# Projections of q, k and v from fp16 high and low parts, and rows sent straight from their buffer, in an attention and expert kernel on one core

## The chip, the core and the metric

The kernel runs on one core of a Trainium2 chip. Engines: PE (TensorE, matmuls), DVE (VectorE), ACT (ScalarE), POOL (GpSimd) and SP (SyncE, which here only issues DMAs). They run side by side and are ordered by semaphores alone. The metric is the device time of one execution in microseconds; the times are medians of runs. The profile comes from one execution of its own.

## The reference

```python
def _L0_attn_ref(target, w_qkv, w_proj, b_proj, ln_gamma, ln_beta):   # target [32, 256, 128]
    qkv = target @ w_qkv                      # then split, 16 heads of 8
    scores = einsum('bhqd,bhkd->bhqk', q, k) / sqrt(8)      # causal mask
    out = einsum('bhqk,bhkd->bhqd', softmax(scores), v)
    x = out @ w_proj + b_proj + target
    return (x - mu) * rsqrt(var + EPS) * ln_gamma + ln_beta
def _L0_ffn_ref(x, Wr, W1, b1, W2, b2):       # 8 experts, hidden 512, the best 2 of each row
    probs = softmax(einsum('bsd,ed->bse', x, Wr));  topv, topi = top_k(probs, 2)
    # out = sum over experts of combine_e * (gelu(x @ W1_e + b1_e) @ W2_e + b2_e)
xn = _layernorm(x)
x = x + _L0_attn_ref(xn, ...) + _L0_ffn_ref(xn, ...)
```

All arrays are fp32. There are 32 sequences of 256 rows, 8192 rows in all.

## The kernel before

It has four parts. In the **prologue** the rows are loaded (`x_all`), normalised (`xn_all`), transposed (`xnT_all`) and given to the router; DVE then finds each row's two experts (`picks`, behind step 0 of the attention) and the place of each of its two copies in a list sorted by expert (`places`, behind step 1), and packs the expert numbers of the 72 tiles of the list into words (`packed_i`) that PE and ACT later read as registers.

The **attention** is a software pipeline over 32 sequences with 36 steps; each step works on several sequences in different stages: PROJECT (q and k, `qk`), MAXIMA (row maxima `m0` to `m11`, and `v`), SOFT (scores `s0` to `s5` in two wide PSUM buffers, ACT's exponential, POOL's causal mask, values `o0`), FINISH (values `o1`, transposes `oT0`, `oT1`, normalised output `onT`, projection `proj`), LAST (second layernorm on DVE, with the residual). The table `USES` gives one order of these uses for all engines:

```python
("maxA", "m0"), ("maxB", "m1"), ("misc", "qk"), ("head", "o1"), ("maxA", "m2"), ("maxB", "m3"),
("misc", "v"), ("maxA", "m4"), ("wide0", "s0"), ("maxB", "m5"), ("wide1", "s1"), ("misc", "oT0"),
("maxA", "m6"), ("maxB", "m7"), ("wide0", "s2"), ("misc", "oT1"), ("maxA", "m8"), ("maxB", "m9"),
("head", "onT"), ("wide1", "s3"), ("maxA", "m10"), ("wide0", "s4"), ("maxB", "m11"), ("head", "o0"),
("misc", "shift"), ("wide1", "s5"), ("head", "proj")
```

Each use has a PSUM buffer (`maxA`, `maxB`, `head`, `misc`, `wide0`, `wide1`); PE counts it filled, its reader counts it emptied. Scores and maxima are products of fp16 high and low parts of q and k; the projection of q, k and v is in fp32. In each step from 2 to 33, POOL sends two tiles of 128 rows to the sorted list `x_slots` in DRAM, one after `m0` and one after `s2`: two copies on POOL make the record and the indices, a copy on ACT makes the rows (`send`), and two indirect DMAs, one for each of a row's two experts, scatter them (a pair, below). In steps 31 to 34 the expert weights come in eight pieces, two a step; ACT takes their fp16 high part, DVE the low.

The **expert tiles**: 72 tiles of 256 rows are read from `x_slots`, transposed on PE (`bank_misc`, `bank_maxA`), split into high and low parts, multiplied with the tile's expert's weights (`wide<-lgT,xnT_all`), put through gelu and the second product, scaled by the row's weight and scattered to `parts_dram`. In the **end** the two parts of each row are read back and added to `x_all`.

In the rows, a matmul with `128*32` or `128*128` names the stationary tile; L1089 is the values, L1134 the projection, L1179 the transposes of an expert tile, L1202 the first product of a tile, L873 a maximum, L662 ACT's copy of the values, L537 a mask, L528 a send.

Of the kernel before, what the change touches and what calls it, by code (L numbers as in the profile page):

```python
# [14 lines left out]
P = 128  # L15


def attention_and_moe(nc, x, w_qkv, w_proj, b_proj, gamma, beta, w_router, w1, b1, w2, b2, out):
# [16 lines left out]
    SW = D + 2  # L35
    NOWHERE = 1 << 29
# [5 lines left out]
    with ctx:  # L42
# [15 lines left out]
        xn_all = sb("xn_all", [P, NT, D])  # L58
# [24 lines left out]
        xbT = sb("xbT", [P, 2, T])  # L83
# [26 lines left out]
        past = probs[:, 4, 0:NS * E].rearrange("p (t e) -> p t e", e=E)  # L110
# [27 lines left out]
        record = sb("record", [P, NT, 2, 2])  # L138
        fill = sb("fill", [P, NS * S // P // 16, SW])
        send = sb("send", [P, 2, 2, SW])  # L140
        send_i = sb("send_i", [P, 2, 2], U32)
# [15 lines left out]
        spare_row = sb("spare_row", [P, NS * 2], I32)  # L157
        dest = sb("dest", [P, DEST_BUFS, 2], I32)
        weight = sb("weight", [P, DEST_BUFS, 2])
        LAST_CHUNKS, PART_BUFS = 8, 4  # L160
        LC = NT // LAST_CHUNKS
        parts = xn_all[:, :, :].rearrange("p (b t c) d -> p b t (c d)", b=PART_BUFS, c=2)
# [24 lines left out]
        xbT_ready = sem("xbT_ready")  # L187
# [23 lines left out]
        send_rows_ready = sem("send_rows_ready")  # L211
        send_ready = sem("send_ready")
# [24 lines left out]
        PROJECT, MAXIMA, SOFT, FINISH, LAST = range(5)  # L237
# [15 lines left out]

        SCORES = [(0, (0,)), (0, (1,)), (1, (0, 1)), (0, (2,)), (0, (3,)), (1, (2, 3))]
# [43 lines left out]
        def steps(eng, step, after=((), ())):  # L298

            first_whole = STAGES - 1  # L300
            count = (B - 1 - first_whole) // 2 * 2
# [4 lines left out]
            with eng.Fori(0, count // 2) as i:  # L306
                for k in range(2):
                    step(i * 2 + (first_whole + k), k)
            for s in range(first_whole + count, B + STAGES - 1):
                step(s, s % 2)  # L310

# [7 lines left out]
        def tiles(eng, step, load=True):  # L319

            experts = experts_of(eng, 0) if load else None
            for s in range(UNROLL):
                step(s, s, experts)
# [14 lines left out]
        def pieces(s):  # L338


            first_piece = 2 * (s - (B - 1)) if isinstance(s, int) else PIECES
            return range(first_piece, first_piece + 2) if 0 <= first_piece < PIECES else ()
# [10 lines left out]
        ROUTE_DONE = 57  # L353
# [13 lines left out]
        def _(sp):  # L367
# [72 lines left out]
            for u in range(2):  # L440
                sp.wait_ge(sent[u], 32 * (NT // 2))

# [21 lines left out]
        def _(pool):  # L464
# [28 lines left out]
            for c in range(2):  # L493
# [739 lines left out]
```

## Time and profile before

| | us |
|---|---|
| median of 3 runs | 970.57 (969.95 to 970.85) |
| profiled execution | 972.66 |
| its span, first to last instruction | 970.9 |

Mean granted TensorE clock 0.935 of full speed. Rows of groups give the time an engine was busy with them, the mean of one and the idle time before them with what ended it ("<-"). Rows of a timeline give start, duration, engine, line and operation, "x2" for two in a row under one start, and in brackets the idle time before. Rows of windows give the length and then the busy time of PE, PE's weight loads, DVE, ACT and POOL with their instructions, the granted clock, the DMA share and GB/s. "remote" is a wait for which the trace shows no releaser.

### The profile page before, as it was taken

The page shows a single profiled execution, that of the slowest core. Times are in us where ns is not written, and L with a number is a line of the kernel's source. Part 1 is how long each engine was busy: PE and PEld are TensorE (multiplying, and loading weights), DVE is VectorE, ACT ScalarE, POOL GpSimd, SP SyncE. Part 2 cuts the span into 40 slices and gives each one's busy share as a digit, 9 for nine tenths or more (in the row PEclk, how much of TensorE's full clock was granted, in tenths as well). Part 3 has the DMA queues.
Part 4 walks back from the last instruction along what each step waited for, and adds up shares of the span by engine and source line. Part 5 has one row for each costly group of instructions (what it writes and reads, how often), then busy time and mean ns, then how long its engine had stood idle before and what let it go on. Part 6 is the DMA issues. An engine that isn't in the chain of part 4 may idle for free. (4 is left out here: it accounts for less than half of the span.)

```text
span 970.9 us, 26079 instructions
## 1 busy us (share of the span) xinstructions
PE 723.2 (74%) x7699; PEld 525.9 (54%) x7700; DVE 654.5 (67%) x1570; ACT 554.1 (57%) x1125; POOL 535.2 (55%) x724
## 2 busy tenths in 40 slices
PE   0455588889898989889898987487887787778710
PEld 0233355656565656556565654266776677767610
DVE  5848767778787878777787876655665566556535
ACT  0561256565665656566656665367777777777700
POOL 6400367677777777776777777424454544445520
PEclk9976799999999999999999998679999999999965
DMA  8911123222222323222222223212222222222169
GB/s 269 320 65 55 56 65 99 84 82 93 71 95 69 101 66 101 74 94 89 75 93 71 97 68 115 72 47 63 67 67 64 68 63 72 60 64 69 48 196 340
DMA packets 107092, 92.85 MB, mean 96 GB/s; under 512 B 16554, under 2 KB 89394, under 8 KB 107060
## 3 DMA queue, kind: packets, MB, share of 16 engines
q1 hardware_dynamic: 89300, 69.82, 23.2%
q0 software_dynamic: 8704, 17.97, 5.7%
q10 hardware_dynamic: 9056, 4.66, 1.6%
q8 instruction: 17, 0.28, 0.1%
q14 instruction: 15, 0.12, 0.0%
HBM read 43.63 MB, written 48.51 MB: 95 GB/s over the span
## 5 line engine op out<-in xcount | busy, mean ns | idle before, releaser
L578 POOL DMA_INDIRECT parts_dram<-o_T,dest x144 | 143.1, 994 | 161.6 <-ACT o_T L714 128.8
L630 ACT ACTIVATE probs<-wide 128x1024 f32<-128x1024 f32 x192 | 188.9, 1018 | 41.2 <-PE wide L1058 17.5
L537 POOL TENSOR_SCALAR_AFFINE_SELECT probs<-probs 128x512 f32<-128x512 f32 (+1 forms) x192 | 148.2, 788 | 71.9 <-ACT probs L630 71.3
L528 POOL DMA_INDIRECT x_slots<-send,send_i x128 | 128.2, 1002 | 71.6 <-POOL send_i L523 40.9
L1202 PE MATMUL wide<-lgT,xnT_all 128*128 128x256 f16 x864 | 110.7, 279 | 52.5 <-DVE lgT L973 35.9
L873 DVE TENSOR_REDUCE shift<-bank_maxA 128x2 f32<-128x512 f32 (+1 forms) x192 | 132.2, 689 | 18.5 <-PE bank_maxA L1072 11.6
L873 DVE TENSOR_REDUCE shift<-bank_maxB 128x2 f32<-128x512 f32 (+1 forms) x192 | 131.6, 685 | 13.1 <-PE bank_maxB L1072 9.9
L687 ACT ACTIVATE probs<-wide,b_all 128x256 f32<-128x256 f32 x288 | 121.6, 482 | 11.3 <-issue 5.1
L1202 PEld LDWEIGHTS wide<-lgT,xnT_all 128*128 x864 | 79.4, 99 | 73.6 <-issue 62.4
L1089 PE MATMUL bank_head<-probs,v_aug 128*32 128x256 f32 (+1 forms) x2048 | 99.6, 336 | 8.6 <-POOL probs L537 8.0
L960 DVE TENSOR_TENSOR probs<-probs 128x512 f16<-128x512 f32 x144 | 99.7, 692 | 4.2 <-issue 1.1
L1068 PE MATMUL bank_maxA<-k_cat,q_diag 128*128 128x128 f16 (+1 forms) x512 | 76.1, 252 | 30.9 <-DVE shift L873 18.1
L662 ACT ACTIVATE o_T<-bank_head 128x512 f32<-128x512 f32 x64 | 38.2, 597 | 104.8 <-remote 67.3
L1089 PEld LDWEIGHTS bank_head<-probs,v_aug 128*32 128x32 f32 x2048 | 59.7, 111 | 49.7 <-issue 17.8
L1054 PE MATMUL wide<-q_diag,k_cat 128*128 128x512 f16 x256 | 77.6, 387 | 0.0
L1068 PE MATMUL bank_maxB<-k_cat,q_diag 128*128 128x256 f16 (+1 forms) x512 | 75.6, 251 | 1.7 <-DVE shift L873 0.3
L898 DVE TENSOR_TENSOR x<-bank_head,xpb 128x256 f32<-128x256 f32 x32 | 13.6, 425 | 88.6 <-PE bank_head L1134 88.6
L1068 PEld LDWEIGHTS bank_maxA<-k_cat,q_diag 128*128 128x128 f16 x512 | 37.1, 99 | 57.3 <-DVE shift L873 27.6
L1068 PEld LDWEIGHTS bank_maxB<-k_cat,q_diag 128*128 128x128 f16 x512 | 41.4, 99 | 35.6 <-DVE shift L873 14.1
L1072 PE MATMUL bank_maxA<-mask,ident 128*128 128x256 f16 (+1 forms) x192 | 60.2, 314 | 0.0
L1072 PE MATMUL bank_maxB<-mask,ident 128*128 128x256 f16 (+1 forms) x192 | 60.2, 314 | 0.0
L1134 PE MATMUL bank_head<-wp,o_nT 128*128 128x128 f32 x128 | 23.1, 304 | 48.0 <-ACT o_T L662 44.6
(173 smaller groups left out, 1385.1 us busy)
## 6 DMA issues: line engine op xcount, KB each, us to landing
qk_rows<-split SPq DMA_DIRECT2D x32, 512.0 KB
x_slots<-fill SPq DMA_DIRECT2D x16, 585.0 KB, 6.8
fill<-x_slots SPq DMA_DIRECT2D x72, 130.0 KB
q_diag<-qk_rows SPq DMA_DIRECT2D x256, 32.0 KB
k_cat<-qk_rows SPq DMA_DIRECT2D x64, 128.0 KB
xn_all<-parts_dram SPq DMA_DIRECT2D x8, 1024.0 KB, 11.8
out<-x_all ACTq DMA_DIRECT2D x8, 512.0 KB, 9.5
parts_dram<-o_T,dest POOLq DMA_INDIRECT x144
```

The lines of the kernel that those rows point to most:

```text
L528: pool.indirect_dma_start(out=x_slots, out_offset=bass.IndirectOffsetOnAxis(ap=send_i[:, u, c:c + 1], axis=0), in_=send[:, u, c, :], in_of ...
L537: pool.affine_select(out=part, in_=part, compare_op=ALU.is_ge, fill=0.0, base=0, pattern=[[0, n], [1, P]], channel_multiplier=-1).then_inc ...
L578: pool.indirect_dma_start(out=parts_dram, out_offset=bass.IndirectOffsetOnAxis(ap=dest[:, of, t:t + 1].bitcast(U32), axis=0), in_=y[:, of ...
L630: act.activation(probs[:, u, :], ps[:, :], ACT.Exp, scale=SCALE).then_inc(empty, 1)
L687: act.activation(hT[:, par, c, :], wide[par][:, S * c:S * (c + 1)], ACT.Gelu, bias=b1_all[:, bass.ds(e, 1), c:c + 1].rearrange("p a b -> p ...
L873: V.tensor_reduce(dst, ps[:, :].rearrange("p (j k) -> p j k", j=nh), axis=AX.X, op=ALU.max, negate=True).then_inc(empty, 1)
L960: V.tensor_tensor(hT_parts[:, par, 1, cs, :], hT[:, par, cs, :], hT_parts[:, par, 0, cs, :], ALU.subtract).then_inc(h_parts_ready, 1)
L1054: last = M(ps[:, 512 * h2:512 * (h2 + 1)], keys[:, gs[0], :], q_diag[:, par, gs[0], 2 * h2:2 * h2 + 2, :], start=True, stop=True)
L1068: M(ps[:, keys * n_:keys * (n_ + 1)], q_diag[:, 1 - par, g, j, P * qt:P * (qt + 1)], k_cat[:, 1 - par, g, 0:keys], start=(n_ == 0), stop=F ...
L1072: M(dst, ident16[:, :], mask16[:, :].rearrange("p (o k) -> p o k", o=1).to_broadcast([P, nh, P]), start=False, stop=True, skip_group_check ...
L1089: last = M(dst, v_aug[:, of, kt, J * g + j, :], p_, start=(kt == 0), stop=(kt == 1), skip_group_check=True)
L1202: last = M(wide[par][:, S * c:S * (c + 1)], w1_parts[:, wp_, bass.ds(e_1, 1), P * c:P * (c + 1)].rearrange("p a d -> p (a d)"), xgT[:, par ...
```

## The change

The line numbers in the excerpts of the order below are each kernel's own. The change has these parts:

- q, k and v are each three products, high by high, high by low and low by high, of fp16 parts of the weights (`w16`) and of the transposed rows (`x16`). ACT makes the high part of the next sequence's rows after `m8`, POOL the low part before mask `s4`.
- Rows are sent straight from `xn_rows`, whose rows now hold 128 values, both weights (one as a difference), the place in `parts_dram`, and the first choice; the copies into `send` and `send_i` on POOL and ACT are gone. DVE finds in each expert tile, with two operations (`chosen`), which of a row's two copies it has.
- beta is added to `x_all` at once, on POOL, behind step 0, in eight sums, rather than per step.
- Packing the expert numbers and splitting b2 moves from the prologue, and from the end of the attention, to the end of step 32.
- POOL's steps are all written out. From step 24 on every second step sends three tiles (after `m0`, `s1`, `s3`), and the weight pieces come one a step. The last tile is sent in step 31.
- The first expert tile's first half stands before step 34 on PE, ACT and DVE.

```diff
-            def send_tile(t, u):
...
-                pool.tensor_copy(send[:, u, :, D:SW].bitcast(I32),
-                                 record[:, bass.ds(t, 1), :, :].rearrange("p o c r -> p (o c) r").bitcast(I32)).then_inc(send_ready, 1)
-                pool.tensor_copy(send_i[:, u, :], slot_i[:, bass.ds(t, 1), :].rearrange("p a d -> p (a d)")).then_inc(send_ready, 1)
-                pool.wait_ge(send_rows_ready, t + 1)
-                pool.wait_ge(send_ready, t * 2 + 2)
-                pool.nop(nofuse=True)
+            pool.wait_ge(w_high, 1)
+            pool.tensor_tensor(w16[:, 1, :], wqkv[:, :], w16[:, 0, :], ALU.subtract).then_inc(w_low, 1)
+            pool.wait_ge(staged, GROUPS)
+            def send_tile(t):
                 for c in range(2):
...
+                    pool.indirect_dma_start(out=x_slots, out_offset=bass.IndirectOffsetOnAxis(ap=slot_i[:, t, c:c + 1], axis=0),
+                                            in_=xn_rows[:, t, :], in_offset=None).then_inc(sent[t % 2], 16)
...
-                pool.tensor_tensor(x_all[:, bass.ds(b * QT, QT), :], x_all[:, bass.ds(b * QT, QT), :],
-                                   beta_bc[:, :].rearrange("p (o d) -> p o d", o=1).to_broadcast([P, QT, D]), ALU.add).then_inc(offset_ready, 1)
+
+            def low_input(b, par):
+                pool.wait_ge(x_high, b + 1)
+                pool.tensor_tensor(x16[:, par, 1, :], xnT_all[:, T * b:T * (b + 1)], x16[:, par, 0, :], ALU.subtract).then_inc(x_low, 1)
...
+            def add_beta():
+                for c in range(BETA_PARTS):
+                    tiles_ = slice(NT // BETA_PARTS * c, NT // BETA_PARTS * (c + 1))
+                    pool.tensor_tensor(x_all[:, tiles_, :], x_all[:, tiles_, :],
+                                       beta_bc[:, :].rearrange("p (o d) -> p o d", o=1).to_broadcast([P, NT // BETA_PARTS, D]), ALU.add).then_inc(offset_ready, 1)
...
+                places = ("m0", "s1", "s3") if (s - TAIL) % 2 == 0 else SEND_AFTER
...
+            return [i for i in range(PIECES) if s == TAIL + i + (i == PIECES - 1)]
...
                 def project_qk():
                     ps, fill_ = room(pe, s, "qk")
+                    pe.wait_ge(x_low, s + 1)
                     for c in range(2):
-                        last = M(ps[:, T * c:T * (c + 1)], wqkv[:, D * c:D * (c + 1)], xnT_all[:, bass.ds(s * T, T)], start=True, stop=True)
+                        for n_, (wp_, xp) in enumerate(PRODUCTS):
+                            last = M(ps[:, T * c:T * (c + 1)], w16[:, wp_, D * c:D * (c + 1)], x16[:, par, xp, :],
+                                     start=(n_ == 0), stop=(n_ == 2))
...
+                if isinstance(s, int) and s == B:
+                    split_b2()
+                    pack_experts()
...
+                    V.scalar_tensor_tensor(out=chosen[:, k, :, :], in0=xg[:, quad, :, D + 4:D + 5].to_broadcast([P, 2, 2]),
+                                           scalar=padded_experts[:, bass.ds(s + 2, 1)], in1=xg[:, quad, :, D + 2:D + 4],
+                                           op0=ALU.not_equal, op1=ALU.mult).then_inc(choosing, 1)
+                    dve.wait_ge(choosing, s + 1)
+                    V.tensor_tensor(chosen[:, k, :, :], chosen[:, k, :, :], xg[:, quad, :, D:D + 2], ALU.add).then_inc(xg_used, 1)
...
-                    V.tensor_copy(weight[:, k, :], xg[:, quad, :, D]).then_inc(xg_used, 1)
...
+            def first_tile():
+                all_emptied(("maxA", "wide0"))
+                pe.wait_ge(piece_low, PIECES)
+                pe.wait_ge(b2_ready, 3)
+                pe.wait_ge(packing, EXPERTS_PACKED)
+                experts = experts_of(pe, 0)
+                tile(0, 0, experts)
+                return experts
```

On POOL, a steady step before, in its loop; `send` and `send_i` are the copies for a send, L528 is the pair, L537 a mask, L546 and L548 the sums with the bias and with beta, L567 the layernorm's power:

```order
L521 COPY send<-record 128x2x2
L523 COPY send_i<-slot_i 128x2
L528 DMA x_slots<-send,send_i 18432x130 [waits send_ready]
L528 DMA x_slots<-send,send_i 18432x130
...
L548 TENSOR_TENSOR x_all<-x_all,beta_bc 128x256
L537 AFFINE_SELECT probs<-probs 128x4x128 [waits emptied_wide1]
...
L537 AFFINE_SELECT probs<-probs 128x1024 [waits emptied_wide1]
L566 ISA
L567 TENSOR_TENSOR rstd<-mv,half 128x2 [waits mv2_ready]
```

And a step after, from the mask of `s5`; L559 is a mask, L550 the pair, L573 the low part of the rows (`x` is `x16`), L568 the bias, L600 the power:

```order
L559 AFFINE_SELECT probs<-probs 128x1024 [waits emptied_wide1]
L600 TENSOR_TENSOR rstd<-mv,half 128x2 [waits mv2_ready]
L550 DMA x_slots<-xn_rows,slot_i 18432x133 x2
L559 AFFINE_SELECT probs<-probs 128x4x128 [waits emptied_wide0]
L568 TENSOR_TENSOR xpb<-xn_rows,bproj_bc 128x256 [waits emptied_head]
L559 AFFINE_SELECT probs<-probs 128x4x128 [waits emptied_wide1]
L559 AFFINE_SELECT probs<-probs 128x1024 [waits emptied_wide0]
L550 DMA x_slots<-xn_rows,slot_i 18432x133 x2
L559 AFFINE_SELECT probs<-probs 128x4x128 [waits emptied_wide1]
L573 TENSOR_TENSOR x<-xnT_all,x 128x256 [waits x_high]
L559 AFFINE_SELECT probs<-probs 128x4x128 [waits emptied_wide0]
L559 AFFINE_SELECT probs<-probs 128x1024 [waits emptied_wide1]
```

The pairs keep their places between the masks, and stand directly behind the instruction ahead of them; the beta sum is gone and a low part stands before the mask of `s4`.

On POOL, the prologue after; L546 is the low part of the weights:

```order
L546 TENSOR_TENSOR w<-wqkv,w 128x384 [waits w_high,stage_copied]
L573 TENSOR_TENSOR x<-xnT_all,x 128x256 [waits x_high,staged]
L573 TENSOR_TENSOR x<-xnT_all,x 128x256 [waits x_high]
L580 TENSOR_TENSOR x_all<-x_all,beta_bc 128x1024 x8
L573 TENSOR_TENSOR x<-xnT_all,x 128x256 [waits x_high]
L550 DMA x_slots<-xn_rows,slot_i 18432x133 [waits route,slots_filled]
```

Before, POOL had nothing between the powers of the first layernorm and its first send; now the eight sums stand there.

On PE, the end of the second last step after; L1203 is the projection, L327 reads the packed expert numbers, L1244 transposes the first expert tile:

```order
L1123 MATMUL wide<-q_diag,k_cat 128x512
L1203 MATMUL bank_head<-wp,o_nT 128x128 [waits emptied_head]
L1203 MATMUL bank_head<-wp,o_nT 128x128
L327 TENSOR_LOAD packed_i [waits b2_ready,piece_low,packing,emptied_wide0,emptied_maxA]
L327 ISA x2
L1244 MATMUL bank_maxA<-ident,fill 128x128 [waits xg_loaded0]
L1244 MATMUL bank_maxA<-ident,fill 128x128
```

Before, this load and these transposes (then L313 and L1179) stood behind the last projection and waited for all six PSUM buffers, all eight weight pieces and b2; now they stand before the last two steps and wait for two of the buffers.

## Rows read from the trace of the kernel before

**Rows 1.** Waits, 130 to 560 us (in total, times, longest, all us).

```profile
DVE x L898 <- PE bank_head L1134: 76.7, 27, 3.9
```

**Rows 2.** Windows: a steady step, one with weight pieces (length; busy by engine).

```profile
333.90:349.55 15.65, 14.00 (x149) 9.46 (x147) 12.15 (x29) 9.45 (x15) 11.38 (x18) 1.00 0.27 86
568.62:585.73 17.11, 13.09 (x143) 8.64 (x141) 13.50 (x29) 10.75 (x16) 12.91 (x18) 1.00 0.36 118
```

**Rows 3.** Timeline of PE, that step (start, duration, operation, idle before).

```profile
339.44 1.51 PE L1089 MATMUL bank_head<-probs,v_aug 128*32 128x256 f32 x32
...
345.69 1.51 PE L1089 MATMUL bank_head<-probs,v_aug 128*32 128x256 f32 x32
```

**Rows 4.** Timeline of ACT in the same step.

```profile
342.66 0.60 ACT L662 ACTIVATE o_T<-bank_head 128x512 f32<-128x512 f32 x1 [2.26 <-remote]
```

**Rows 5.** Timeline of POOL in the same step.

```profile
336.40 0.72 POOL L548 TENSOR_TENSOR x_all<-x_all,beta_bc 128x256 f32 x1
337.08 1.67 POOL L537 TENSOR_SCALAR_AFFINE_SELECT probs<-probs 128x512 f32<-128x512 f32 x2
...
339.79 1.00 POOL L528 DMA_INDIRECT x_slots<-send,send_i  x1 [0.78 <-POOL send_i L523]
341.09 1.04 POOL L528 DMA_INDIRECT x_slots<-send,send_i  x1 [0.30 <-issue]
...
344.54 1.09 POOL L537 TENSOR_SCALAR_AFFINE_SELECT probs<-probs 128x1024 f32<-128x1024 f32 x1 [1.18 <-ACT probs L630]
345.74 0.73 POOL L567 TENSOR_TENSOR rstd<-mv,half 128x2 f32<-128x2 f32 x1
...
347.55 1.06 POOL L528 DMA_INDIRECT x_slots<-send,send_i  x1 [0.79 <-POOL send_i L523]
```

**Rows 6.** Timeline of an early step, where a pair meets the values.

```profile
123.93 2.79 PE L1089 MATMUL bank_head<-probs,v_aug 128*32 128x256 f32 x32 [1.08 <-POOL probs L537]
...
126.12 0.96 POOL L528 DMA_INDIRECT x_slots<-send,send_i  x1 [0.30 <-issue]
...
128.03 0.69 DVE L873 TENSOR_REDUCE shift<-bank_maxA 128x2 f32<-128x512 f32 x1 [3.56 <-PE bank_maxA L1072]
```

**Rows 7.** Timeline of PE: fp16 matmuls and the fp32 product for q and k.

```profile
331.58 0.39 PE L1068 MATMUL bank_maxA<-k_cat,q_diag 128*128 128x256 f16 x2
...
344.63 1.03 PE L1096 MATMUL bank_misc<-xnT_all,wqkv 128*128 x4
```

**Rows 8.** Costliest groups of POOL by form (busy us, mean ns | idle before).

```profile
L537 POOL TENSOR_SCALAR_AFFINE_SELECT probs<-probs 128x512 f32<-128x512 f32 x128 | 79.7, 637 | 33.7 <-ACT probs L630 33.2
```

**Rows 9.** Timeline of DVE in the prologue.

```profile
70.58 0.69 DVE L808 TENSOR_TENSOR probs<-logits,red 128x512 f32<-128x512 f32 x1
...
102.78 0.76 DVE L848 TENSOR_TENSOR probs<-tile_start,ends 128x576 f32<-128x576 f32 x1
...
107.05 0.17 DVE L862 TENSOR_TENSOR packed_i<-packed_i 128x10 int32<-128x10 int32 x1
```

**Rows 10.** Timeline of the tail, DVE and POOL.

```profile
606.70 2.14 DVE L913 SCALAR_TENSOR_TENSOR y<-x,mv,gamma_bc 128x128 f32<-128x128 f32 x2
606.75 1.67 POOL L537 TENSOR_SCALAR_AFFINE_SELECT probs<-probs 128x512 f32<-128x512 f32 x2
```

**Rows 11.** Timeline of DVE behind the last projection.

```profile
624.63 1.22 DVE L940 TENSOR_TENSOR xnT_all<-stage,xnT_all 128x1024 f16<-128x1024 f32 x1
...
628.08 0.48 DVE L945 MEMSET split<- 128x512 uint32 x1
```

**Rows 12.** Timeline of PE at the end of the attention part.

```profile
614.34 2.06 PE L1089 MATMUL bank_head<-probs,v_aug 128*32 128x256 f32 x32 [2.67 <-POOL probs L537]
...
621.99 1.19 PE L1134 MATMUL bank_head<-wp,o_nT 128*128 128x128 f32 x4 [0.56 <-ACT o_nT L626]
...
635.86 0.64 PE L1179 MATMUL bank_maxA<-ident,fill 128*128 128x128 f32 x2
```

**Rows 13.** Timeline of DVE among the expert tiles.

```profile
706.82 0.42 DVE L973 TENSOR_TENSOR lgT<-bank_misc,lgT 128x256 f16<-128x256 f32 x1 [1.82 <-ACT lgT L702]
```

More of the change, by code:

```diff
@@ L296, in beyond, with steps @@
             return s > n if isinstance(s, int) else True
-        def steps(eng, step, after=((), ())):
-            first_whole = STAGES - 1
-            count = (B - 1 - first_whole) // 2 * 2
+        def steps(eng, step, after=((), ()), first_tile=None, written_out=False):
+            experts = None
+            first_whole = STAGES - 1 if not written_out else TAIL
+            count = TAIL - first_whole
             for s in range(first_whole):
@@ L305, in steps @@
                     other()
-            with eng.Fori(0, count // 2) as i:
-                for k in range(2):
-                    step(i * 2 + (first_whole + k), k)
+            if count:
+                with eng.Fori(0, count // 2) as i:
+                    for k in range(2):
+                        step(i * 2 + (first_whole + k), k)
             for s in range(first_whole + count, B + STAGES - 1):
+                if s == B + 2 and first_tile:
+                    experts = first_tile()
                 step(s, s % 2)
+            return experts
         def experts_of(eng, i):
@@ L317, in expert_of, with tiles @@
             return (experts >> BITS * (k + 2 - back)) & (E - 1)
-        def tiles(eng, step, load=True):
-            experts = experts_of(eng, 0) if load else None
-            for s in range(UNROLL):
+        def tiles(eng, step, load=True, experts=None, begun=0):
+            for s in range(begun, UNROLL):
                 step(s, s, experts)
@@ L567, in step @@
                     pool.tensor_tensor(rstd2[:, :], mv2[:, :, 1], half[:, 0:QT], ALU.pow).then_inc(rstd2_ready, 1)
-            steps(pool, step)
+            steps(pool, step, after=((add_beta,),), written_out=True)
             def tile(s, k, experts):
@@ L977, in tile @@
                     low_hidden(s - 1, 1 - par, 1)
-            tiles(dve, tile, load=False)
+            steps(dve, step, after=((picks,), (places,)), first_tile=lambda: tile(0, 0, None))
+            tiles(dve, tile, load=False, begun=1)
             for c in range(LAST_CHUNKS):
@@ L1035, in _ @@
             pe.wait_ge(logits_ready, GROUPS // 4)
+            pe.wait_ge(w_low, 1)
             def count_picks():
@@ L1205, in tile, with first_tile @@
                             last.then_inc(h_filled, 1)
-            tiles(pe, tile)
+            def first_tile():
+                all_emptied(("maxA", "wide0"))
[3 more added lines that the diff above has]
+                experts = experts_of(pe, 0)
+                tile(0, 0, experts)
+                return experts
+            experts = steps(pe, step, after=((), (count_picks,)), first_tile=first_tile)
+            all_emptied(filled)
+            tiles(pe, tile, experts=experts, begun=1)
 _INS = {
```

188 lines of the change are left out of this document (109 added, 79 removed).

## The prediction

> **What bounds the kernel now.** I read the waits first, between 130 and 560 us, where the attention steps repeat. VectorE (DVE) waits 27 times for the projection, 76.7 us in all and so 2.8 a step [rows 1]. Then one step by its window: 15.65 us, with PE 14.00, DVE 12.15, ACT 9.45 and POOL (GpSimd) 11.38 busy [rows 2]. No engine is full, so a chain across engines sets the step; the timeline shows which. The first head half's values are done on PE at 339.44 + 1.51 = 340.95 [rows 3], but ScalarE's (ACT's) copy of them, o_T, starts only at 342.66, after a wait of 2.26 [rows 4]. Between the two stands POOL's pair of indirect DMAs: 339.79 to 340.79 and 341.09 to 342.13 [rows 5]. The copy starts 0.53 after the pair ends. The projection, and DVE's wait for it, hang behind this copy. The second half's values end at 345.69 + 1.51 = 347.20 [rows 3] and the next pair begins at 347.55 [rows 5], so they just get away.
> That it is the pair, and not ACT, shows where a pair lies over the second half: values end at 123.93 + 2.79 = 126.72, the pair at 126.12 + 0.96 = 127.08, and the maximum that DVE takes of the next bank, whose wait of 3.56 is put down to PE, starts at 128.03 [rows 6]. A completion of PE that falls due while POOL issues such a pair reaches the others about 0.5 to 1 us after the pair. So the places of the pairs decide the step, more than the matmuls.
>
> **Attention steps 2 to 23 (22 of them).** Removed from POOL before each pair: two copies (the gap from the mask's end to the first DMA, 337.08 + 1.67 = 338.75 to 339.79, is 1.04) and the beta sum of 0.72 ahead of the masks [rows 5]. In place of the 1.04 I put the 0.30 that stands between the two DMAs of a pair. The pair behind mask s2 then ends at 338.75 + 0.30 + 1.00 + 0.30 + 1.04 = 341.39; + 0.53 gives 341.92 for ACT's copy, against 342.66: 0.74 a step on the chain. The beta sum's 0.7 lies on POOL ahead of masks that wait for ACT's exponential anyway; it counts nothing, and POOL's new low part (another 0.72 before mask s4, where POOL waited 1.18 at s5 [rows 5]) takes about its place. The mask that follows the pair also comes 0.7 earlier, which only helps. ACT loses two copies a step, which I count at nothing, since it waits for the values all the same.
> The fp16 products: q and k took 1.03 in fp32 [rows 7]. Six fp16 matmuls of 256 columns replace them; two take 0.39 with their drain [rows 7], so six take at most 3 x 0.39 = 1.17, and 0.7 by my estimate, as the drain (some 0.17) counts once. The gain of 0.3 stands before o1, and o1 waits for mask s5, which ends at 344.54 + 1.09 = 345.63, 0.06 before o1 starts at 345.69 [rows 5, 3]. So it is hidden: nothing. v goes from four to six short matmuls in a place where the maxima wait for DVE: nothing as well.
> I take 0.75 a step: 22 x 0.75 = -16.5. Bounds: +0.5 a step if the second pair gets in the way (rival B), and -1.7 (0.75, and the rest of the hold, 1.71 from 340.95 to 342.66, if it goes as a whole).
> Steps 24 to 31: every second step now sends three tiles, the third behind mask s3; its pair (2.3 with gaps) delays masks s4 and s5 in four steps, 1.9 each, +7.6, less 2.3, as POOL has a wait of 1.18 before s5 of which I let half, 0.58 in four steps, cover it; against 8 steps' gain of 0.75: -6.0 + 7.6 - 2.3 = -0.7.
>
> **Prologue.** Beta is now added for all rows at once, in eight POOL sums of 1024 elements a partition, behind step 0, while DVE begins the router's choice. POOL's affine select costs 0.637 at 512 elements [rows 8] and 1.09 at 1024 [rows 5]: fixed 0.185. The beta sum of 256 took 0.72 [rows 5]: (0.72 - 0.185) x 4 + 0.185 = 2.33, x 8 = 18.7 us (bounds: four times 0.72 is 2.9, so 23; the select's 1.09 by 8 is 8.7). They start at about DVE's L808, 70.58 [rows 9], 0.3 later. L808 has two inputs in SBUF. The nearest rows: two DVE operations with two SBUF inputs took 2.14 together, from 606.70, while POOL ran two masks from 606.75 to 608.42 [rows 10]. The first came through only when both masks had ended. By that L808 stands until the eight are through: about 89.0, +18.1, and the first steps +0.3. Everything of the router hangs on it.
> The Trainium skill ("SBUF — State Buffer", section "Who interferes with whom") says that a VectorE instruction with two SBUF inputs contends with a GpSimd instruction that reads SBUF, and that the one which issues first blocks the other; the trace agrees with its 2.14. By it VectorE might get in between two of the eight sums, and the sum would be 5 us lower; that is rival A, whose price I take from rows.
> Against it: packing the experts, 102.78 to 107.05 + 0.17 = 107.22 [rows 9], goes out of the prologue: -4.5 with its gap; three short DVE operations for the new fields +0.35. Sum: 18.4 - 4.5 + 0.35 = +14.3. Bounds: -3.9 (no collision) and +19 (2.9 a sum).
>
> **Tail.** Two steps with two pieces of weights took 17.11 instead of 15.65 [rows 2]; the pieces now come one per step, their DVE part of 1.22 stands where DVE waits 2.8 for the projection [rows 11, 1]: -2.9. Steps 32 and 33 have no sends left: PE waited 2.67 for a mask there at 614.34 [rows 12]; about 1.7 of it goes. Packing and b2 (4.5 and 2.4, partly in DVE's waits) stand in step 32: +1.0. The first tile's transposes and its wide matmuls now stand before the last steps' work, in PE's gaps. The second tile's transposes can follow the last projection, 621.99 + 1.19 = 623.18, + 0.5 = 623.7, against 635.86 [rows 12]: -12.2. DVE, which must then make the second tile's low part at about 625.3, is free at 628.08 less the two pieces 2.44 that stood there [rows 11], so at 625.6: it just fits. The first tile in the gaps costs the last steps +1.7 (its wide matmuls, some 2.7, less a gap of 1.0). So -10.5, and the tail: -2.9 - 1.7 + 1.0 - 10.5 = -14.1. If nothing of the early tile is won back: -3.6.
>
> **Expert tiles.** 72 tiles of some 4 us; each gets one more short DVE operation (two in place of one copy) of 0.15 to 0.35, before the low part, where DVE waits 1.82 for ACT [rows 13]. Nothing, while that wait stays; without its cover 72 x 0.1 = 7 us. The sends' rows of 133 numbers rather than 130 move 2% more bytes: nothing.
>
> **Sum.** 970.9 + 14.3 - 16.5 - 0.7 - 14.1 + 0 = 953.9 span. The profiled execution of before was 972.66 for a span of 970.9, and the median 970.57 is 2.09 under it: 953.9 + 1.76 - 2.09 = 953.6.
>
> **Rivals.**
> A: the eight sums don't hold DVE as a block. If DVE gets in after each, L808 and its followers each wait for a rest of 2.33 at most, and their two-input operations are few: +13 instead of +18, 948. If there is no collision, or if POOL is the one to wait: 18.1 less, 935. For it: every long wait of DVE in the trace covers masks of 0.6 to 1.1, none of eight in a row. Against: rows 10 show two masks in a row passed over. Chance 0.2.
> B, the slower side: the pair behind mask s5. Its place in the step was M + 1.9, M being the mask's end (345.63, pair at 347.55); rstd ends at 345.74 + 0.73 = M + 0.84 [rows 5], so it now begins at M + 1.14. The second half's values end at M + 1.57 (347.20), which lies in the pair, until M + 3.5. They and the maximum behind them come out at M + 4.0, where DVE wanted the maximum at 347.6 = M + 2.0: DVE stands 2.0 a step, as in rows 6, where it stood 3.56. Against: POOL's rstd waits for DVE's mv, which can move the pair back behind the values; and DVE has 2.8 of wait a step to pay from. It decides once that new wait is over 1.1 a step (the gain of 0.74 and the 0.3 off the early matmuls). Half of the remaining 2.0 from that store gives 15.65 + 0.5, +11 over 22 steps in place of -16.5: 953.6 + 27.5 = 981. Chance 0.18.
> C: the earlier pair brings nothing, because ACT's copy then waits for the exponential of the next scores, or since the chain closes elsewhere (maxima on DVE): 953.6 + 16.5 = 970. Chance 0.1. D: the hold goes further than I count, 1.5 a step: 953.6 - 16.5 = 937. Chance 0.07.
>
> **How the numbers follow.** My forecast 0.45, with its own range 944 to 965 (beta's +14.3 against +19, the tail's -14.1 against -3.6, half a step's gain more or less). A 0.2, D 0.07, C 0.1, B 0.18. Nothing under 0.2% (1.9 us) can be told from no change here. Faster: forecast 0.45, A, D, half of C's spread: 0.74; same 0.04, out of C; slower 0.22: B, and the dear end of C. The range 922 to 980 leaves out the worst of B and what would need A and D together.
>
> **What would show it.** Right: L808's answer in the changed prologue is one DVE operation some 18 us long under POOL's eight sums of 2.3; steps of 14.9 by their windows; ACT's o_T copy 1.5 after the values instead of 2.26 of wait; the second tile's transposes about 0.5 behind the last projection. Wrong: sums much longer or shorter than 2.33, or short DVE operations between them (A); a DVE wait of 2 us a step at the first maximum behind the second values, with POOL's DMA over their end (B); a step of 15.6 with the copy earlier (C). The prediction as a whole is wrong if the steady step gets longer, since no other term is as large as that one.

## The result and the profile after

| | before | after |
|---|---|---|
| median, us | 970.74 (8 runs, 968.47 to 974.84) | 990.05 (8 runs, 987.21 to 992.87) |
| ratio | | 1.0194, 95% interval 1.0173 to 1.0216 |
| span of the profiled execution | 970.9 | 988.1 |

The change made the kernel 1.9% slower; 953.6 was forecast. The span by stages, cut at the first exponential of a sequence on ACT (sequence 0 to 31) and at the first product of the second expert tile:

| stage | before | after | difference | forecast |
|---|---|---|---|---|
| to the exponential of sequence 0 | 112.07 | 119.79 | +7.7 | +14.3 |
| sequence 0 to 22 | 347.40 | 355.13 | +7.7 | -16.5 |
| sequence 22 to 31 | 143.68 | 152.84 | +9.2 | -3.6 |
| sequence 31 to the second tile | 35.09 | 28.32 | -6.8 | -11.2 |
| from there to the end | 332.68 | 331.98 | -0.7 | 0 |

So the kernel lost where most was expected from it. First the windows of a steady step after and of three of those in which a third tile is sent or a weight piece loaded (columns as in [rows 2]):

```profile
377.48:393.68 16.20, 13.48 (x150) 9.04 (x149) 13.25 (x29) 8.91 (x13) 10.65 (x13) 1.00 0.29 94
474.92:493.56 18.64, 13.51 (x150) 9.30 (x149) 12.57 (x29) 9.75 (x14) 12.64 (x15) 1.00 0.26 80
509.11:529.34 20.23, 14.85 (x148) 9.96 (x146) 13.57 (x30) 9.86 (x15) 13.06 (x15) 0.92 0.35 106
545.37:564.29 18.92, 13.44 (x147) 8.79 (x146) 15.28 (x30) 9.86 (x15) 12.47 (x15) 1.00 0.48 146
```

PE, ACT and POOL are all less busy than in the 15.65 of [rows 2], DVE is 1.10 busier, and the step is 0.55 longer; the granted clock is 1.00 in both. So the time went into waits, or into DVE's longer operations, which the first experiment tells apart. The waits of the changed kernel from 130 to 560 us:

```profile
ACT o_T L690 <- PE bank_head L1154: 83.6, 45, 3.6
...
DVE shift L920 <- remote: 31.0, 20, 1.7
...
DVE x L945 <- PE bank_head L1203: 22.6, 24, 3.7
```

DVE's wait for the projection fell from 76.7 [rows 1] to 22.6. In its place DVE waits 20 times, 1.6 us each, at a row maximum (`shift`) which before followed on at once. The timeline of a steady step shows where, first POOL, then PE, ACT and DVE:

```profile
387.09 1.09 POOL L559 TENSOR_SCALAR_AFFINE_SELECT probs<-probs 128x1024 f32<-128x1024 f32 x1 [0.58 <-ACT probs L665]
388.29 0.72 POOL L600 TENSOR_TENSOR rstd<-mv,half 128x2 f32<-128x2 f32 x1
389.21 1.03 POOL L550 DMA_INDIRECT x_slots<-xn_rows,slot_i  x1 [0.20 <-issue]
390.55 0.96 POOL L550 DMA_INDIRECT x_slots<-xn_rows,slot_i  x1 [0.30 <-issue]
```

```profile
388.23 1.51 PE L1154 MATMUL bank_head<-probs,v_aug 128*32 128x256 f32 x32 [0.24 <-POOL probs L559]
...
389.90 0.27 PE L1137 MATMUL bank_maxA<-mask,ident 128*128 128x256 f16 x1
```

```profile
385.21 0.60 ACT L690 ACTIVATE o_T<-bank_head 128x512 f32<-128x512 f32 x1 [1.37 <-PE bank_head L1154]
...
391.23 0.60 ACT L690 ACTIVATE o_T<-bank_head 128x512 f32<-128x512 f32 x1 [2.52 <-PE bank_head L1154]
```

```profile
391.96 0.69 DVE L920 TENSOR_REDUCE shift<-bank_maxA 128x2 f32<-128x512 f32 x1 [1.63 <-remote]
```

The mask of `s5` ends at M = 388.18. The pair begins at M + 1.03, where it stood at M + 1.9 before [rows 5]. The second half's values end at 389.74, inside the pair, where before they were out 0.35 ahead of it [rows 3, 5]. ACT's copy of them starts at 391.23, 1.49 late, and DVE gets m2, which PE had at 390.17, at 391.96. The other pair of the step ends earlier, as forecast: the copy of the first half's values waits 1.37 instead of 2.26 [rows 4]. So the step gained at one pair and lost more at the other.

In the prologue, DVE's choice of experts, and POOL beside it:

```profile
72.26 2.12 DVE L839 TENSOR_TENSOR probs<-logits,red 128x512 f32<-128x512 f32 x1
...
76.45 0.69 DVE L843 TENSOR_TENSOR prob<-prob,red 128x512 f32<-128x512 f32 x1
...
77.90 2.00 DVE L846 TENSOR_TENSOR probs<-prob,top 128x512 f32<-128x512 f32 x1
79.93 2.72 DVE L847 TENSOR_TENSOR probs<-probs,order 128x512 f32<-128x512 f32 x1
82.68 0.69 DVE L848 TENSOR_REDUCE red<-probs 128x64 f32<-128x512 f32 x1
83.40 1.99 DVE L849 TENSOR_TENSOR probs<-order,red 128x512 f32<-128x512 f32 x1
85.43 2.24 DVE L851 TENSOR_SCALAR xn_rows<-red 128x64 f32<-128x64 f32 x1
87.70 2.73 DVE L852 SCALAR_TENSOR_TENSOR probs<-probs,prob 128x512 f32<-128x512 f32 x1
...
91.19 1.99 DVE L846 TENSOR_TENSOR probs<-probs,top 128x512 f32<-128x512 f32 x1
```

```profile
71.44 21.19 POOL L580 TENSOR_TENSOR x_all<-x_all,beta_bc 128x1024 f32<-128x1024 f32 x8
```

No operation of DVE stood still for all eight sums. Six operations with two inputs, and L851 with one, each waited for the end of the sum under way and then ran: the seven took 15.8 instead of 4.4, +11.4, against the +18.1 forecast. The reductions (0.69) were not touched, and neither was L843, which began 0.10 ahead of the third sum. POOL lost time as well: a sum took 2.33 to 2.39 where no such operation of DVE fell into its start, as the prediction had sized it, and 2.78 to 2.80 in the six where one did (2.65 on average). This is the Trainium skill's rule of whoever issues first ("SBUF — State Buffer", section "Who interferes with whom"), and the first half of rival A.

### The profile page after: what moved, and what is told of

The parts are those of the page before. It is cut to its first block, busy times and chain, and to the rows that moved or that the text cites. A ratio compares the mean times of both kernels' runs of the same rounds, so it can differ in the third digit from the quotient of the medians.

```text
span 988.1 us, 25266 instructions
## 1 busy us (share of the span) xinstructions
PE 709.5 (72%) x7827; PEld 516.8 (52%) x7828; DVE 718.5 (73%) x1644; ACT 534.8 (54%) x1062; POOL 536.9 (54%) x605
## 4 chain that ended last, share of the span: by engine, by line
PE 41%; DVE 19%; issue 11%; ACT 11%; another core or an unknown queue 6%; DMA 5%; SPq 3%; ACTq 1%; DVEq 1%; POOL 1%; POOLq 0%
PE bank_head L1154 7%; PE wide L1268 6%; PE wide L1119 5%; ACT probs L710 5%; DVE shift L920 4%; PE bank_maxA L1133 4%; PE bank_maxB L1133 3%; DMA xn_rows<-parts_dram 3%; PE bank_misc L1180 3%; PE bank_head L1203 2%; PE bank_maxB L1259 2%; PE bank_maxA L1137 2%; PE bank_maxB L1137 2%; ACT o_T L690 2%
## 5 line engine op out<-in xcount | busy, mean ns | idle before, releaser
L559 POOL TENSOR_SCALAR_AFFINE_SELECT probs<-probs 128x512 f32<-128x512 f32 (+1 forms) x192 | 153.6, 802 | 148.4 <-ACT probs L665 148.1
L550 POOL DMA_INDIRECT x_slots<-xn_rows,slot_i x128 | 126.9, 991 | 47.9 <-issue 32.5
L1154 PE MATMUL bank_head<-probs,v_aug 128*32 128x256 f32 (+1 forms) x2048 | 99.0, 334 | 14.3 <-POOL probs L559 13.6
L1259 PE MATMUL bank_maxB<-xnT_all,probs 128*128 x864 | 56.1, 221 | 2.0 <-DVE probs L1014 1.5
L1259 PE MATMUL bank_head<-xnT_all,probs 128*128 x864 | 55.2, 219 | 0.0
```

Of the source, the lines that this page charges most:

```text
L550: pool.indirect_dma_start(out=x_slots, out_offset=bass.IndirectOffsetOnAxis(ap=slot_i[:, t, c:c + 1], axis=0), in_=xn_rows[:, t, :], in_of ...
L559: pool.affine_select(out=part, in_=part, compare_op=ALU.is_ge, fill=0.0, base=0, pattern=[[0, n], [1, P]], channel_multiplier=-1).then_inc ...
L1154: last = M(dst, v_aug[:, of, kt, J * g + j, :], p_, start=(kt == 0), stop=(kt == 1), skip_group_check=True)
L1259: last = M(results[:, D * t:D * (t + 1)], hT_parts[:, par, hp, c, P * t:P * (t + 1)], w2_parts[:, wp_, bass.ds(e_2, 1), c, :].rearrange("p ...
```

## Experiments

The chips differ: the median of the kernel before lies between 970 and 983. So a total is given as a ratio to the kernel before on the same chip (with its 95% interval); the changed kernel itself was timed only for the result. Steps are compared by the mean distance between the exponentials of sequences 4 and 22: 15.67 before, 16.25 after. Over these steps the granted clock is 1.00 in all kernels but before_sends_moved.

**pair_behind_m2.** In POOL's step, on the changed kernel:

```diff
+                    if what == "m0" and sends(s, what) and has(s, MAXIMA):
+                        full(pool, s, "m2")
                     for t in sends(s, what):
```

> The changed kernel, but POOL's pair of sends after m0 first waits until PE has filled the bank of m2, so that the second half's values and m2 are done before the pair starts. Theory H (a completion of PE that falls due from about 0.6 us into the pair reaches the others about 0.5 us after the pair): the wait of 1.6 for m2 in each steady step goes, steps fall from 16.22 to 15.3 (15.0 to 15.65), total about 990 - 20 x 0.9 - 4 = 968. Rival P (the step is longer because POOL's new low part and the beta-free POOL collide with DVE's two-input operations, 2.50 instead of 1.22 for the two pairs of them): steps stay at 16.2, total 990, or longer as POOL waits more.

Measured 959.54, ratio to before 0.9756 (0.9679 to 0.9833); the step 14.73. One wait took 1.5 us out of each step. The pair now waits for PE (first row), and ACT's copy follows the values (second and third row):

```profile
308.51 1.03 POOL L550 DMA_INDIRECT x_slots<-xn_rows,slot_i  x1 [1.46 <-PE bank_maxA L1139]
```

```profile
306.28 1.51 PE L1156 MATMUL bank_head<-probs,v_aug 128*32 128x256 f32 x32 [0.24 <-POOL probs L559]
```

```profile
307.86 0.60 ACT L692 ACTIVATE o_T<-bank_head 128x512 f32<-128x512 f32 x1 [1.10 <-PE bank_head L1156]
```

ACT starts 0.07 behind PE. H holds, P falls: the four operations of the second layernorm in which DVE collides with POOL still take DVE 2.37 a step (2.43 in the changed kernel, 1.17 before). The gain was larger than the 0.9 expected. The step is now 0.94 under the kernel before, which fits the 0.9 that the copy of the first half's values comes earlier.

**memset_for_pair.** Do other long POOL instructions hold the values as well?

```diff
+                        if what == "m0" and s < TAIL:
+                            for c in range(2):
+                                pool.wait_ge(busy, t + c)
+                                pool.memset(fill[:, :, :], 0.0).then_inc(busy, 1)
```

> The changed kernel, but in steps 2 to 23 the four instructions after m0 are two memsets of 1.1 us each instead of two indirect DMAs; the 22 tiles left out are sent before step 34, which adds some 57 us there, so only the steady steps count. If it is the indirect DMAs that hold PE's completions: ACT's copy of the second half's values starts within 0.1 of PE's end, the wait for m2 is gone and steps are 15.3 to 15.7. If any long POOL work in that place does it: the copy waits 1.5 and the steps stay at 16.2.

One execution, 1032.58 with the late sends; the steady steps are 14.5 and 15.6 in turn (mean 15.07, below the 15.3 to 15.7 expected; why they alternate stays open).

```profile
312.06 2.27 POOL L600 MEMSET fill<- 128x1197 f32 x2
```

```profile
311.30 1.51 PE L1163 MATMUL bank_head<-probs,v_aug 128*32 128x256 f32 x32 [0.25 <-POOL probs L560]
```

```profile
312.88 0.60 ACT L699 ACTIVATE o_T<-bank_head 128x512 f32<-128x512 f32 x1 [1.11 <-PE bank_head L1163]
```

PE ends at 312.81, inside the memsets, and the copy starts at 312.88. So it is the indirect DMA that goes with the late values, not a busy POOL. In the steps of both lengths the copy follows PE at once; all 21 groups of values between 130 and 560 us that no DMA is near are copied 0.06 to 0.07 behind PE.

**single_sends.** The step rebuilt by what this says: the even tile's pair behind m2, the odd tile's two DMAs alone, where no values are under way; two tiles in each step to the end.

```diff
+                    if has(s, SEND) and what in ("s1", "s4"):
+                        t = 2 * (s - SEND) + 1
+                        c = ("s1", "s4").index(what)
+                        pool.indirect_dma_start(out=x_slots, ... slot_i[:, t, c:c + 1] ...).then_inc(sent[t % 2], 16)
```

> The changed kernel, two tiles a step up to step 33: the even tile's pair behind m2 as in pair_behind_m2, the odd tile's two DMAs alone, one after mask s1, one after mask s4, so that none lies over the first half's values. Theory H: ACT's copy of the first half's values comes within 0.1 of PE's end instead of 0.9 behind it, steady steps fall from 14.73 to 13.9 to 14.4; steps 24 to 31 like them; total about 945. Rival (the copy's wait behind the first values is not on the path, DVE's own work is): steps stay at 14.7, total 955.

Measured 930.92, 14 less than expected, ratio 0.9584 (0.9555 to 0.9613); the step 14.04, within what theory H gave. The copy of the first half's values, 0.06 behind PE:

```profile
307.85 1.51 PE L1162 MATMUL bank_head<-probs,v_aug 128*32 128x256 f32 x32
```

```profile
309.42 0.60 ACT L698 ACTIVATE o_T<-bank_head 128x512 f32<-128x512 f32 x1 [0.61 <-PE bank_head L1162]
```

**single_over_values.** The same with `("s1", "s3")` in place of `("s1", "s4")`, which puts one lone DMA over the values.

> single_sends, but the odd tile's second DMA stands behind mask s3 instead of s4, so that one lone DMA lies over the first half's values. In single_sends completions due 0.57 and 0.88 into a lone DMA came out at once. If only pairs hold completions: ACT's copy comes within 0.1 of PE's end, steps 14.0 to 14.2. If any indirect DMA that overlaps the values group delays it: the copy comes 0.4 to 1.5 late and the steps are 14.4 to 14.8.

One execution, 952.29; the step 14.74, with the same DMAs in number.

```profile
318.34 0.97 POOL L600 DMA_INDIRECT x_slots<-xn_rows,slot_i  x1 [0.16 <-issue]
```

```profile
317.38 1.51 PE L1162 MATMUL bank_head<-probs,v_aug 128*32 128x256 f32 x32
```

```profile
319.71 0.60 ACT L698 ACTIVATE o_T<-bank_head 128x512 f32<-128x512 f32 x1 [1.37 <-PE bank_head L1162]
```

The values end at 318.89, 0.55 into the DMA; the copy starts 0.82 later, 0.40 behind the DMA's end. A single DMA is enough, and its place alone is worth 0.7 a step; the 14.74 is a mean of 18 steps of that one execution, all between 14.46 and 15.00.

**fp32_projection.** The titular part undone, on the changed kernel:

```diff
-                        for n_, (wp_, xp) in enumerate(PRODUCTS):
-                            last = M(ps[:, T * c:T * (c + 1)], w16[:, wp_, D * c:D * (c + 1)], x16[:, par, xp, :],
+                        last = M(ps[:, T * c:T * (c + 1)], wqkv[:, D * c:D * (c + 1)], xnT_all[:, bass.ds(s * T, T)], start=True, stop=True)
```

> The changed kernel with the projections of q, k and v in fp32 again: no low part on POOL, xbT copied by ACT as before. Theory H: the steady step stays at 16.2 (o1 waits for mask s5, not for the projection); only the first steps gain 1.5 and steps 24 to 31 a little; 986 to 989. Rival P (POOL's low part is what costs): steps fall to 15.7, total 978.

Measured 987.50, ratio 1.0057 (1.0018 to 1.0095); the step 16.40. In two_sends_throughout, on the same chip and with fp16, it is 16.39. The projection does not matter to the step; P falls again. The first exponential came at 112.16, 7.6 earlier where 1.5 was expected. Of this 3.0 is no gain of the edit: in this execution DVE's last normalisation ended at 60.00, in that of the changed kernel at 62.99. The rest is the sums: without POOL's low parts ahead of them they start at 61.78, not 71.44, and have ended (82.1) before the second half of the router's choice.

**two_sends_throughout.**

```diff
-            if s < TAIL:
+            if True:
                 places = SEND_AFTER
```

> The changed kernel, but every step sends two tiles, up to step 33; nothing sends three. If the third pair behind s3 is what makes the steps 24, 26, 28, 30 cost 18.7 to 20.2: steps 24 to 31 fall to 16.2 each, -10, less +2 for sends that now lie in steps 32 and 33: 982. If instead the weight pieces do it: unchanged steps, 990.

Measured 990.48, ratio 1.0081 (1.0042 to 1.0119). From sequence 22 to 31 it took 147.32 instead of 152.84, -5.5, where -10 was expected; behind that, to the second tile, 31.3 instead of 28.3. The four long steps stood among short ones (15.5 to 16.0), so less could be won than their lengths suggested: nine distances of two_sends_throughout are 0.2 under nine of its steady ones, those of the changed kernel 6.6 over. What remains long is the step that begins with the exponential of sequence 24 (18.92), and there the rival of the expectation, the weight pieces, has a part. The waits for DMAs in the changed kernel from 474.92 to 627.76, the longest in PE's timeline, and SP's own timeline there:

```profile
PE bank_maxA L1133 <- DMA k_cat<-qk_rows: 5.5, 4, 2.5
```

```profile
512.46 0.48 PE L1133 MATMUL bank_maxA<-k_cat,q_diag 128*128 128x128 f16 x4 [2.45 <-DMA k_cat<-qk_rows]
```

```profile
504.67 0.44 SPq L409 DMA_DIRECT2D stage<-in_w  x1
505.21 4.78 SPq L423 DMA_DIRECT2D q_diag<-qk_rows  x4
510.05 0.42 SPq L424 DMA_DIRECT2D k_cat<-qk_rows  x1
...
514.96 1.28 SPq L423 DMA_DIRECT2D q_diag<-qk_rows  x3
```

SP issues a piece of 512 KB and then the loads of q and k behind it; four loads spread over 4.78 instead of three over 1.28, and PE waits for k. In the kernel before, one such wait of 1.8 stands in that stretch. In single_sends, where no step sends three tiles, PE waits 7.6 for k there, and the nine distances are 9.0 longer than nine steady ones. No run takes the weight pieces away, so how much of this they cost is not shown.

**beta_per_step.**

```diff
-            steps(pool, step, after=((add_beta,),), written_out=True)
+            steps(pool, step, written_out=True)
```

with the sum of 256 elements back in each step.

> The changed kernel with beta added per step on POOL again, not in eight sums. In the changed kernel eight of DVE's operations in the router's choice took 16.7 us instead of 5.0 while the sums ran. Theory A (each DVE operation that reads two SBUF inputs waits for the POOL sum in progress): these go back to 0.69 (0.2 the small one), the first exponential of the attention comes at 108 to 109 instead of 119.8; steady steps stay at 16.2 or gain at most 0.1, as POOL's 0.7 lies where it waits for ACT; total 990 - 11 = 979. Rival (the prologue's loss is from the low parts of weights and rows on PE's way): the first exponential stays after 117.

Measured 984.96, ratio 1.0141 (1.0098 to 1.0184); first exponential 105.79, DVE's choice back at 0.69 an operation; the step 16.31. Theory A holds. Counted from DVE's last normalisation (60.07 here, 62.99 in the changed kernel) the first exponential comes 11.1 earlier, which is the price of the sums. The total fell by 5 and not by 11, as the beta sums now stand in the attention: it took 1.8 more from sequence 0 to 22, 2.3 from 22 to 31 (155.1) and 1.5 from there to the second tile.

**pack_in_prologue.** `pack_experts()` behind `places` again.

> The changed kernel with the packing of the experts back in the prologue, behind places. First exponential +4.5 to +5. If the packing block at the end of step 32 stands wholly on the path (PE waited 4.4 for DVE's o_n at 634.0): the tail from the last sequence's exponential to the second expert tile is 5 to 8 shorter (28.3 before the edit), total 986 to 990. If it is hidden there: the total rises by 4.5 to 994.

Measured 989.84, ratio 1.0210 (1.0181 to 1.0239). From sequence 31 to the second tile 21.9 instead of 28.3, -6.4; the first exponential, counted from the last normalisation (59.92), came 5.2 later. So the block stands on the path in both places; moving it bought nothing that can be measured. In the changed kernel PE showed it:

```profile
634.00 1.11 PE L1180 MATMUL bank_misc<-ident,o_T 128*128 128x128 f32 x4 [4.44 <-DVE o_n L929]
```

**all_mended.** single_sends with the edits of beta_per_step and pack_in_prologue.

> single_sends with beta per step and the packing in the prologue. If the three costs are separate they add: the first exponential at 108.5 + 4.7 = 113, 945 - 11 - 2 = 932 (925 to 945). If beta in each step holds DVE's two-input operations up in the shorter step: +0.3 a step, 942.

Measured 933.68, ratio 0.9614 (0.9586 to 0.9642), no better than single_sends. The first exponential comes 7.6 earlier, but the step is 14.49 instead of 14.04: in a shorter step beta's sum is no longer hidden, and 18 x 0.45 = 8.1 are lost. DVE is 0.52 a step busier than in single_sends, nearly all of it in the four operations of the second layernorm (2.50 instead of 1.92), so the second guess of the expectation fits best, though its total of 942 started from a single_sends of 945.

**beta_among_tiles.** single_sends with the eight sums on POOL in the expert tiles 2 to 7.

> single_sends with the eight beta sums moved from behind step 0 to the expert tiles 2 to 7, where POOL idles. If the sums cost what DVE's waits in the prologue showed (16.7 less 5.0 us): the first exponential at 106 to 109 instead of 117.5, and among the tiles DVE's two-input operations wait again, by at most 2.65 each for 8 sums, partly in waits of 1.8 a tile: +2 to +8. Total 931 - 10 + 5 = 926. If DVE's loss there is as large as in the prologue: 931.

Measured 933.16, ratio 0.9610 (0.9584 to 0.9635). The first exponential at 105.05, 12.5 earlier; from the first product of tile 2 to the last of tile 72 it took 293.0 instead of 282.7, 10.3 more. So the sums cost about as much here. But the operations that stood are others: one sum with two inputs (`chosen`) and five casts with one, two of them for two sums in a row:

```profile
612.85 5.11 DVE L1021 CAST probs<-probs 128x512 f16<-128x512 f32 x1
```

```profile
613.00 4.66 POOL L580 TENSOR_TENSOR x_all<-x_all,beta_bc 128x1024 f32<-128x1024 f32 x2
```

The neat alternation of the prologue is thus no rule for every case; the two masks of [rows 10] passed an operation over in the same way.

**single_sends_fp32.** single_sends with the edit of fp32_projection.

> single_sends with the fp32 projections, so that the fp16 products are judged where no pair holds the step. PE is busy 13.6 of 14.17 us a step in single_sends; fp32 adds 0.3 for q and k and 0.28 for v less: 0.5 a step. Theory 1 (PE now sets the step): steps 14.04 to 14.5, +9 over the steady part, less 8 in the prologue, where the first exponential came at 112.2 instead of about 119 with fp32: total about 932. Theory 2 (the projections stay hidden as they were with the pair): steps 14.0, total 923.

Measured 923.93, ratio 0.9524 (0.9489 to 0.9558), the fastest kernel here. The step is 13.97, so theory 2 holds: even in the short step the fp32 products are hidden. The first exponential is 5.9 earlier than in single_sends. Of this 0.6 is an earlier start of the execution, and the rest is DVE's choice of experts, which takes 5.3 less since the sums start at 61.27 instead of 68.74. So the fp16 products bring nothing, and their low parts cost by standing ahead of the sums; from the last normalisation to DVE's first operation of the choice it is 8.8 with them and without.

**before_sends_moved.** The kernel before, with the sends placed as in single_sends (the even tile's pair behind m2, too):

```diff
+                    if what == "s1" and has(s, SEND):
+                        send_tile(s * 2 + (1 - 2 * SEND), 1)
+                    if what == "s4" and has(s, SEND):
+                        scatter(1, range(1, 2))
```

> The kernel before, unchanged but for where its sends stand: the even tile's pair waits for m2, the odd tile's two DMAs stand alone, after masks s1 and s4 (its copies after s0 on ACT and after s1 on POOL). The copies on POOL, beta per step and the fp32 projections stay. If the overlap with the values alone set the step in both kernels: steps fall from 15.67 to 14.3 to 14.8 (POOL has 11.4 us of work in it and an extra gap of 1), total 970 - 22 x 1.1 = 946. If the direct sends and the beta at once were needed for the gain: 15.2 or more, total 960 or more.

Measured 1017.58, ratio 1.0383 (1.0335 to 1.0430): slower, the opposite of what I expected; the step 17.04. The hold is small (the copy starts 0.13 behind PE here, 0.05 to 0.43 in all steps), but the values themselves come late, so late that the lone DMA after `s4` (335.34 here) begins before they end:

```profile
331.83 1.00 POOL L531 DMA_INDIRECT x_slots<-send,send_i  x1 [0.78 <-POOL send_i L523]
332.85 2.32 POOL L540 TENSOR_SCALAR_AFFINE_SELECT probs<-probs 128x1024 f32<-128x1024 f32 x3
```

```profile
334.00 1.82 PE L1097 MATMUL bank_head<-probs,v_aug 128*32 128x256 f32 x32 [2.07 <-POOL probs L540]
```

Two copies, a gap of 0.78 and beta stand ahead of mask `s2`, which ran as soon as POOL was free; the values wait 2.07 for the mask. A part of the 17.04 is the clock. The granted clock was 0.95 over these steps, and lay near its lower level for a while after such a wait (0.58 from 353 to 356 us, behind a wait of PE of 2.15):

```profile
174.50:481.18 306.68, 263.18 (x2594) 174.73 (x2593) 252.70 (x505) 173.12 (x271) 205.33 (x307) 0.95 0.24 78
353.00:356.00 3.00, 3.00 (x26) 1.93 (x18) 0.39 (x2) 1.98 (x4) 0.81 (x1) 0.58 0.07 23
```

With beta in each step and the same places, but direct sends, all_mended has a step of 14.49. It differs from this kernel in the fp16 products as well, which bring nothing, and in POOL's written-out steps, which no run takes back. So the direct sends, which save 1.04 a send, are very probably what makes the new places affordable, and the part of the change that pays.

## Why the prediction was wrong

The step that failed is the choice between the forecast and rival B. The sum took 0.75 a step for the earlier pair behind `s2` and left the pair behind `s5` out of it, though rival B had written down that this pair moves from M + 1.9 to M + 1.14 while the values end at M + 1.57. Measured: M + 1.03, and M + 1.56. There was nothing to weigh: both numbers came from rows, and the values had to fall into the pair. I gave it 0.18 on the ground that mv could hold the pair back and that DVE's wait of 2.8 would pay. The first did not happen (0.20 ahead of the pair, "issue"); the second paid in part, as B had priced it: +0.5 a step forecast, +0.58 measured. B's price was right partly by luck: it let the values out at M + 4.0, half a microsecond behind the pair, while ACT had them at M + 3.05, 0.28 before the pair's end, and DVE its maximum at M + 3.78. B's total of 981 was nearest, 9 short.

**Prologue, +14.3 against +7.7.** The direction was right, the wait as one block wrong: +11.4 by alternation. Each sum alone was sized right (2.33). DVE's choice began 1.7 later than before, but 1.3 of this lies ahead of all edits: the last normalisation ended at 62.99 instead of 61.73, and over the executions here it ends anywhere between 59.4 and 63.5. The low parts' own share is 0.4, where 0.3 was forecast. Without that late start the stage would be +6.5, which fits 11.1 for the sums by beta_per_step less 4.5 for the packing.

**Steps 2 to 23, -16.5 against +7.7.** The term of the first pair was right in kind: the copy's wait fell by 0.9. With the second pair mended the same kernel gained 0.94 a step on the kernel before, and 1.63 with both out of the values' way. That the projections' fp16 brings nothing was right, though the six products for q and k take 0.82 and not 0.7.

**Steps 24 to 31, -0.7 and -2.9 against +9.2.** Most of the miss is the same pair once more: the sum gave eight steps 0.75 each, -6.0, and a steady step took 0.58 more, about +4.6. The third sends were sized right, 7.6 - 2.3 = 5.3 against 5.5 by two_sends_throughout. In the step of 20.23, the pair after `s3` (519.33) lies over the first values and the one after `m0` over the second. About 2 are left. The weight pieces' loads, spread over these steps, stand on SP ahead of q and k, and PE waited 5.5 for k; the prediction counted their DVE part and not their DMA. That they are the 2 is argued and not shown.

**Tail, -11.2 against -6.8.** The early first tile works: the second tile's first product starts 4.0 behind the end of the last projection, where it was 15.1, and its transposes 0.8 behind it. Packing and b2 together were priced at 1.0, and packing alone is worth 6.4 there; without it the tail would have gained 13.

**Expert tiles, 0 against -0.7.** Right in size, which fits that the two operations lie in DVE's waits.

## What to carry to other kernels

When an edit makes an engine earlier, write down for each of its long instructions what other engines finish beneath it, before and after; a pair of DMAs that moved by 0.9 us cost more in each step than all that the edit saved there. If one such instruction delays a group's results, look for the places in the order where it lies over nothing of that kind, and hold it there by a wait rather than by luck. An edit to the precision of a product is worth its time only if that product stands on the path: here two pairs of kernels with and without it had the same step (16.39 and 16.40; 14.04 and 13.97).

## What the runs showed of the hardware

Values that PE finishes while POOL issues an indirect DMA reach ACT late: by 1.49 when they end 0.53 into a pair, 0.82 when 0.55 into a lone DMA, 0.08 or less when the DMA begins after them or POOL runs a memset of the same length. Counted over all kernels of this case, between 130 and 560 us: 388 groups of values ended under a DMA of the sends or between the two of a pair, and ACT's copy started 0.05 to 2.3 behind them, half of them 0.9 or more. Of the 380 others 368 were copied 0.06 to 0.08 behind PE, and the 12 late ones (0.49 to 0.73) had ended within 0.3 of such a DMA's end, so that they had run beside it. The amount is no constant: values that ended 0.2 to 0.4 into the first or only DMA came 0.2 to 0.4 late in 30 of 31 cases. And the release does not wait for the pair's end, as the 0.28 above shows. But not every result is held. In single_sends, for example, a maximum and a transpose of PE ended under the lone DMA of 305.53 to 306.51, at 306.09 and 306.40, and ACT took the transpose's result at once:

```profile
305.53 0.98 POOL L600 DMA_INDIRECT x_slots<-xn_rows,slot_i  x1 [0.16 <-issue]
```

```profile
305.96 0.44 PE L1204 MATMUL bank_head<-ident,o_n 128*128 128x128 f32 x2
```

```profile
306.43 0.39 ACT L669 ACTIVATE o_nT<-bank_head 128x256 f32<-128x256 f32 x1 [0.44 <-issue]
```

The held ones are the values (32 matmuls on 32 columns each) and what PE finishes behind them; but a maximum far behind the values also came up to 0.5 late under a lone DMA of single_sends, and 0.7 late under a pair in the kernel before. The prediction's rule, that any completion is held, was too wide. What in the chip makes the difference stays open; the ends of matmuls are modelled, so that PE may really be later there than its rows say.
